# Attention values of a two-layer vision tower: projected in token rows and moved to their blocks by on-chip transfers

### Which function is being tuned?

```python
# layer 0, x of shape (64, 36, 192)
q, k, v = split(x @ w_qkv + b_qkv)            # each (b, n, 12, 16)
attn = softmax(mask(einsum('bihd,bjhd->bhij', q, k) * scale))
out = einsum('bhij,bjhd->bihd', attn, v).reshape(b, n, 192)
out = out @ w_proj + b_proj
# layer 1: v = heads(x @ Wv + bv); scores get relative-position terms
out = einsum('bhij,bhjd->bhid', softmax(scores), v)
```

### What does the change do?

`front_v` projects a tile's 108 rows at once: two matmuls (the two halves of the features) of 192 columns, the heads reordered so that the even heads come first. `copy_v` is one ScalarE copy of the pair's rows to `v_rows`. Six transfers (three images, two sides) on the queue of SyncE bring each image's rows to `v_sides`. A new `spread_v` on ScalarE copies each side from there into `vblk`. In layer 0 it stands at the end of the step, in layer 1 at the start of the next; layer 1's `copy_v` moves ahead of the exponentials.

```diff
-            def front_v(weights, banks, sides=(0, 1)):
+            def front_v(weights, n, sides=(0, 1)):
                 for u in sides:
-                    for b in range(GI):
-                        for c in range(2):
-                            rows = HC + c
-                            for h in range(2):
-                                heads = weights[0:rows, c, :].rearrange("p (k h d) -> p k h d", k=6, h=2)[:, :, h, :]
-                                last = nc.tensor.matmul(bk(banks[u])[64 * h:64 * h + NTOK, b * 96:(b + 1) * 96],
-                                                        xnT_a[0:rows, u, c, b * NTOK:(b + 1) * NTOK], heads,
-                                                        start=(c == 0), stop=(c == 1))
+                    for c in range(2):
+                        rows = HC + c
+                        last = nc.tensor.matmul(bk(n)[0:TT, u * C:(u + 1) * C].rearrange("p (h k d) -> p h k d", h=2, k=6),
+                                                xnT_a[0:rows, u, c, :],
+                                                weights[0:rows, c, :].rearrange("p (k h d) -> p h k d", k=6, h=2),
+                                                start=(c == 0), stop=(c == 1))
...
+            def move_v(at, s):
+                sp.wait_ge(sem["v_copied"], at + 1)
+                plain(sp)
+                sp.wait_ge(sem["vblk_ready"], at)
+                plain(sp)
+                for b in range(GI):
+                    for h in range(2):
+                        sp.dma_start(v_sides[s][64 * h:64 * h + NTOK, :, b * HC:(b + 1) * HC],
+                                     v_rows[s][b * NTOK:(b + 1) * NTOK, :, h * HC:(h + 1) * HC])\
+                            .then_inc(sem["v_moved"], 16)
...
             with sp.Fori(4, NP) as i:          # SyncE, layer 0
-                load_pixels(i)
+                load_pixels(i, 0)
+                move_v(i - 2, 0)
+                load_pixels(i, 1)
                 save_norm(i - 4)
...
             with sp.Fori(3, NP) as i:          # SyncE, layer 1
                 load_terms(i)
                 load_norm(i)
+                move_v(i + NP - 1, 1)
                 store_rows(i - 3)
...
-            def copy_v(at, banks):             # ScalarE
+            def copy_v(at, n, s):
                 act.wait_ge(sem["v_ps"], at + 1)
+                A.activation(v_rows[s], bk(n)[0:TT, 0:2 * C].rearrange("p (u c) -> p u c", u=2), ACT.Copy)\
+                    .then_inc(sem["v_copied"], 1)
+
+            def spread_v(at, s):
+                act.wait_ge(sem["v_moved"], 96 * (at + 1))
                 for h in range(2):
                     rows = slice(64 * h, 64 * h + NTOK)
                     last = A.activation(vblk[rows, :, :, 16 * h:16 * h + 16],
-                                        ps[rows, banks[0]:banks[1] + 1, 0:GI * 96]
-                                        .rearrange("p u (g d) -> p u g d", d=D), ACT.Copy)
+                                        v_sides[s][rows].rearrange("p u (g d) -> p u g d", d=D), ACT.Copy)
                 last.then_inc(sem["vblk_ready"], 1)
...
                     keep_qk(c)                 # ScalarE, end of a layer-0 step
+                if a is not None:
+                    spread_v(a, 0)
...
             def step1(n, a, b, c):             # ScalarE, layer 1
                 if b is not None:
+                    spread_v(NP + b, 1)
                     for m in range(3):
                         copy_turned(NP + b, m, TURN1)
...
                     copy_values(NP + b, 0)
                 if a is not None:
+                    copy_v(NP + a, V1, 1)
                     exponentials(NP + a, 1.0 / (3.0 * D) ** 0.5)
                 if c is not None:
                     copy_norm(4, c)
-                if a is not None:
-                    copy_v(NP + a, V1)
...
             def step1(a, b, c, idle=0):        # TensorE, layer 1
-                    pe.wait_ge(sem["vblk_ready"], NP + b + 1)
                     turn(NP + b, TURN1)
                 if a is not None:
                     pe.wait_ge(sem["load_xnT"], a * 16 + 16)
+                    if b is not None:
+                        pe.wait_ge(sem["v_copied"], NP + b + 1)
                     front_v(slab("v1"), V1, (0,))
                 if b is not None:
+                    pe.wait_ge(sem["vblk_ready"], NP + b + 1)
                     pe.wait_ge(sem["pT_ready"], 3 * (NP + b) + 3)
                     values(NP + b, 0)
```

More of the change, by code:

```diff
@@ L91, in build @@
             xn0 xn1 xn2 xn4 xnT_ps0 xnT_ps1 xnT_ps2 xnT_ps4 xnT0 xnT1 xnT2 xnT4
-            h0 h1 h2 h3 q_ps k_ps v_ps vblk_ready qz_ready kblk_ready s_ps biased biased2
+            h0 h1 h2 h3 q_ps k_ps v_ps v_copied v_moved vblk_ready qz_ready kblk_ready s_ps biased biased2
             row_max centred exped row_sum pn_ready pt_ps pT_ready o_ps oT_ready y_ps
@@ L201, in build @@
         f_oT = in_big(128, 2, 2, TT)
+        spare = x_sb.rearrange("p u x -> p (u x)")
+        v_rows = [in_big(TT, 2, C), spare[0:TT, 0:2 * C].rearrange("p (u c) -> p u c", u=2)]
+        v_sides = [in_big(SLOT, 2, GI * HC),
+                   spare[0:SLOT, 2 * C:2 * C + 2 * GI * HC].rearrange("p (u x) -> p u x", u=2)]
         rel_low = big[0:BP, 0:REL_LOW].rearrange("p (i r x) -> p i r x", i=NTOK, r=4)
@@ L275, in build @@
         norm_bank = {0: 2, 1: 7, 2: 6, 4: 6}
-        V0, V1 = (2, 3), (2, 3)
+        V0, V1 = 2, 2
         TURN0, TURN1, TURN_LAST = (6, 7, 2), (0, 1, 6), (6, 5, 2)
@@ L317, in _, with load_pixels, move_first @@
                 .then_inc(sem["side_tables"], 16)
[L319 to L326, removed]
+            def load_pixels(i, u):
+                before = (i - 1) * 2 + u
+                sp.wait_ge(sem["xg_ready"], before + 1)
+                plain(sp)
+                sp.wait_ge(sem["ssq_ready"], GI * (before + 1))
+                plain(sp)
+                sp.dma_start(x_sb[:, u, :], x_in[i * 2 + u]).then_inc(load_x[u], 16)
+            def move_v(at, s):
+                sp.wait_ge(sem["v_copied"], at + 1)
+                plain(sp)
+                sp.wait_ge(sem["vblk_ready"], at)
+                plain(sp)
+                for b in range(GI):
[3 more added lines that the diff above has]
+                            .then_inc(sem["v_moved"], 16)
+            def move_first(at, s):
+                sp.wait_ge(sem["v_copied"], at + 1)
+                for b in range(GI):
+                    for h in range(2):
+                        sp.dma_start(v_sides[s][64 * h:64 * h + NTOK, :, b * HC:(b + 1) * HC],
+                                     v_rows[s][b * NTOK:(b + 1) * NTOK, :, h * HC:(h + 1) * HC])\
+                            .then_inc(sem["v_moved"], 16)
             def save_norm(i):
@@ L332, in save_norm @@
                 sp.dma_start(saved[i], xnT_c[0:HC].rearrange("p u c t -> p (u c t)")).then_inc(sem["xnT_saved"], 16)
-            for i in range(1, 4):
-                load_pixels(i)
+            load_pixels(1, 0)
+            load_pixels(1, 1)
+            load_pixels(2, 0)
+            move_first(0, 0)
+            load_pixels(2, 1)
+            load_pixels(3, 0)
+            move_v(1, 0)
+            load_pixels(3, 1)
             with sp.Fori(4, NP) as i:
-                load_pixels(i)
+                load_pixels(i, 0)
+                move_v(i - 2, 0)
+                load_pixels(i, 1)
                 save_norm(i - 4)
-            for i in range(NP - 4, NP):
+            move_v(NP - 2, 0)
+            save_norm(NP - 4)
+            move_v(NP - 1, 0)
+            for i in range(NP - 3, NP):
                 save_norm(i)
@@ L389, in store_rows @@
                     .then_inc(sem["xn_stored"], 16)
[L391 to L394, removed]
+            for i in range(1, 3):
+                load_terms(i)
+                load_norm(i)
+                move_v(NP + i - 1, 1)
             with sp.Fori(3, NP) as i:
@@ L400, in _ @@
                 sp.dma_start(big[:, part], moe_in[:, part]).then_inc(sem["moe_weights"], 16)
+            move_v(2 * NP - 1, 1)
             store_rows(NP - 3)
@@ L482, in transpose_norm @@
                 last.then_inc(xnT_ps[k], 1)
-            def front_v(weights, banks, sides=(0, 1)):
+            def front_v(weights, n, sides=(0, 1)):
                 for u in sides:
-                    for b in range(GI):
-                        for c in range(2):
-                            rows = HC + c
-                            for h in range(2):
-                                heads = weights[0:rows, c, :].rearrange("p (k h d) -> p k h d", k=6, h=2)[:, :, h, :]
-                                last = nc.tensor.matmul(bk(banks[u])[64 * h:64 * h + NTOK, b * 96:(b + 1) * 96],
-                                                        xnT_a[0:rows, u, c, b * NTOK:(b + 1) * NTOK], heads,
-                                                        start=(c == 0), stop=(c == 1))
-                last.then_inc(sem["v_ps"], 1) if u else None
+                    for c in range(2):
```

(6 more changed lines are left out.)

### Where does the old version spend its time?

How to read it: one execution, slowest core, us unless ns; L and a number is a source line. 1 busy time by engine, 2 the same in 40 slices (tenths; PEclk the granted TensorE clock), 3 DMA queues, 4 the chain that set the end, 5 groups by cost and what they waited for, 6 DMA issues and landing times.

```text
span 656.5 us, 20618 instructions
## 1 busy us (share of the span) xinstructions
PE 599.3 (91%) x7960; PEld 534.1 (81%) x7961; DVE 411.5 (63%) x883; ACT 246.5 (38%) x668; POOL 265.2 (40%) x461
## 2 busy tenths in 40 slices
PE   8879899999999999998899777999998759999994
PEld 6768789898888988888777766799998539999994
DVE  4545767878768777765852583888887262443431
ACT  2333544536464454643433401455545202112110
POOL 3121644627254372734552001332441016766762
PEclk9959999999999999998999987999999759999998
DMA  7400011011110101000000054255554101112110
GB/s 253 157 23 21 23 31 43 11 40 30 30 40 10 40 15 36 10 10 2 13 0 22 4 186 136 59 168 154 159 172 118 31 10 45 47 56 60 52 45 12
DMA packets 22074, 38.97 MB, mean 59 GB/s; under 512 B 3542, under 2 KB 15998, under 8 KB 21902
## 3 DMA queue, kind: packets, MB, share of 16 engines
q1 hardware_dynamic: 18574, 29.40, 15.3%
q0 software_dynamic: 3024, 5.32, 2.8%
q10 hardware_dynamic: 432, 3.63, 1.5%
HBM read 27.57 MB, written 11.64 MB: 60 GB/s over the span
## 4 chain that ended last, share of the span: by engine, by line
PE 60%; DVE 13%; issue 8%; POOL 5%; DVEq 3%; ACT 2%; DMA 1%; SPq 0%; POOLq 0%; ACTq 0%
PE ps L428 7%; PE ps L412 7%; PE ps L508 7%; PE ps L909 6%; PE ps L458 5%; PE ps L923 4%; PE ps L437 4%; PE ps L492 3%; PE ps L480 2%; DVEq L1458 2%; PE ps L621 2%; DVE col L1002 2%; DVE big L1277 2%; PE ps L782 2%; PE ps L518 2%
## 5 line engine op out<-in xcount | busy, mean ns | idle before, releaser
L1787 POOL TENSOR_SCALAR col<-col 108x2 f32<-108x2 f32 x44 | 10.8, 246 | 153.1 <-DVE col L971 151.0
L909 PE MATMUL ps<-kT_all,big 96*128 96x128 f32 x504 | 60.6, 276 | 2.1 <-DVE big L1441 1.8
L909 PEld LDWEIGHTS ps<-kT_all,big 96*128 96x128 f32 x504 | 57.9, 191 | 4.4 <-DVE big L1441 3.8
L508 PE MATMUL ps<-kblk,qz 64*108 64x144 f32 x792 | 57.5, 299 | 1.4 <-DVE sc_a L1294 1.4
L1767 ACT ACTIVATE big<-ps 128x384 f32<-128x384 f32 x42 | 20.6, 490 | 100.1 <-PE ps L909 100.1
L508 PEld LDWEIGHTS ps<-kblk,qz 64*108 64x108 f32 x792 | 52.4, 179 | 4.7 <-DVE sc_a L1294 1.6
L492 PE MATMUL ps<-wc,xnT_a 96*36 96x96 f32 (+1 forms) x1056 | 52.7, 252 | 0.0
L458 PE MATMUL ps<-tokc,xg 128*108 128x192 f32 x264 | 49.2, 331 | 0.5 <-DVE xg L1031 0.5
L492 PEld LDWEIGHTS ps<-wc,xnT_a 96*36 96x36 f32 (+1 forms) x1056 | 46.8, 115 | 2.1 <-issue 0.2
L1518 ACT ACTIVATE pTa<-ps 100x432 f32<-100x432 f32 x66 | 30.3, 529 | 37.4 <-PE ps L518 37.2
L923 PE MATMUL ps<-big 128*128 x252 | 44.3, 326 | 0.0
(11 more groups left out here) (225 smaller groups left out, 1381.9 us busy)
## 6 DMA issues: line engine op xcount, KB each, us to landing
x_sb<-x_in SPq DMA_DIRECT2D x22, 324.0 KB, 2.9
big<-moe_in SPq DMA_DIRECT2D x8, 672.0 KB, 5.5
wc<-w_in ACTq DMA_DIRECT2D x1, 2833.5 KB, 9.7
rel_scratch<-big SPq DMA_DIRECT2D x6, 445.5 KB
xg<-rel_scratch SPq DMA_DIRECT2D x11, 243.0 KB
rel_scratch<-xnT_c SPq DMA_DIRECT2D x11, 162.0 KB, 2.0
xnT_a<-rel_scratch SPq DMA_DIRECT2D x11, 162.0 KB, 2.2
h_rows<-hres SPq DMA_DIRECT2D x11, 162.0 KB
```

Source lines behind the costliest of these rows:

```text
L508: last = nc.tensor.matmul(dst, q[rows, i0:i0 + TT], k[rows, :, j0:j0 + NTOK], start=(b == 0), stop=(b == GI - 1))
L909: last = nc.tensor.matmul(bank(u, m // 3)[:, m % 3 * TM:(m % 3 + 1) * TM], w1_now[0:HC + c, u, c, m * 128:(m + 1) * 128], mxT[0:HC + c, u, ...
```

### How fast was the old version?

| | before |
|---|---|
| median of 3 runs | 656.61 us (654.33 to 658.05) |
| profiled execution, its own time | 658.32 us |
| its span, and mean granted TensorE clock | 656.5 us, 0.955 |
| TensorE matmul busy | 599.3 us, 91% |
| VectorE busy | 411.5 us, 63% |
| ScalarE busy | 246.5 us, 38% |
| GpSimd busy | 265.2 us, 40% |
| chain of waits that ended last | TensorE 60%, VectorE 13%, issue 8%, GpSimd 5%, ScalarE 2% |
| value projection (24 matmuls a pair, 22 times) | 52.7 us of matmul |
| copies into `vblk` (two a pair) | 28.2 us of ScalarE |

### Did it help?

New time over old: 1.049, so slower.

| | before | after |
|---|---|---|
| median | 656.57 us (654.33 to 658.05) | 688.67 us (684.51 to 692.86) |
| ratio, with 95% interval | | 1.049 (1.042 to 1.056) |
| span of the profiled execution, mean granted clock | 656.5 us, 0.955 | 686.1 us, 0.929 |
| TensorE matmul busy | 599.3 us | 599.2 us |
| ScalarE busy | 246.5 us | 258.5 us |

The change made the kernel slower by 32 us in the median. The spans of the two profiled executions are 29.6 us apart, and the row for layer 1 holds 29.5 us of that, in ten steps. Layer 0 comes out even (281.3 and 281.1 us); a first copy that comes 3.0 us later and a stretch between the layers that is 2.7 us shorter nearly cancel.

What follows compares the result with a forecast made beforehand. The prediction took TensorE, running almost without a gap, to bound the first layer, and held that in the second TensorE doesn't wait on the projection. 656.6 + 3 (first layer) + 2 (second) gave about 662 us, range 653 to 674.

Steps and rivals of the forecast that it cites:

- the term for the second layer: Second layer: copy ahead of the exponentials and six transfers, each about 2.0 us to landing, put at 0.2 us a step, +2 us.
- 1.05 was forecast without its working: First layer, end of ScalarE's step: the spread pushes the turned copies, and so the value product, by about 1.05 us.
- the gain: First layer, TensorE: value projection as four matmuls of 192 columns, 1.53 us for 2.25, so 0.72 us a step goes.
- The sum for that layer, +3 us: First layer: 1.05 us of delay net of 0.72 is +0.33 us a step, over some ten steps +3 us.
- the second layer doesn't wait for its projection: Second layer: after the projection TensorE still waits 0.28 us for VectorE's normalized rows; a shorter projection mostly lengthens that wait.

### Why was the prediction wrong?

It forecast slower, 662 us, and the kernel took 688.67. The direction held; the size was off by nearly the whole of layer 1's loss.

**The main cause.** In the second layer the values of a pair now pass through a loop that each step must go round once: value product of the pair before, second half of the projection, copy, six transfers issued one after another, landing, spread, turned copies, value product. It takes 11.7 us, where the kernel before had steps of 9.48 us. (The spread copies the rows that have landed into the blocks that the value product reads; the turned copies bring it the transposed probabilities.) The issues alone are 4.96 us of it, at 0.78 to 0.83 us each. With two transfers a pair in place of six, the values of two of three images left out and the rest as it was, the steps took 9.70 us and the kernel 663.35 us. With the second layer put back alone it took 656.59 us, level with before.

**The step that failed** is the term for the second layer: 0.2 us a step, +2 us in eleven steps, for a copy moved ahead of the exponentials and six transfers that must be done before the next step's turned copies. It was 29.5 us in ten steps. Three things were wrong in it.

- The six transfers were counted by their landing, about 2.0 us. That size was right: the last one's issue and landing took 2.00 us. Their issues, one after another, were not counted at all. The row loads of that layer hold the queue for 0.34 us each. At that price the loop would be about 9.1 to 9.5 us, an estimate: five issues with the gaps between them would take 1.95 us in place of 4.18, and the last one's 2.00 us would stay or shorten with its issue by 0.44. That is about the 9.48 us that a step took before. These transfers took 0.78 us each, and the loop came out above.
- The loop was not summed. The prediction had the path from the copy to the next step's turned copies, but did not follow it round, through value product and projection back to the copy. Only such a sum shows that there is no slack: what is added to one member is added to every step. Transfers with less to move showed it: with one of two tiles the six issues were 0.39 us shorter and the step 0.46, with 32 of 36 rows 1.14 and 1.12 us.
- The clock was left out. Where TensorE waits in the loop, its granted clock fell in some steps. Before the step with a granted clock of 0.58 it had waited 4.28 us for the turned copies; in that step, mostly at the 1.2 GHz level, the scores took 4.66 us against 2.46 at 2.4 GHz, and the step 14.28 us. With two idle matmuls in the wait the steps at the lower clock went, but for the last, and the kernel took 682.56 us: about 6 us of the loss were the clock, 23 the loop. What decides in which steps it falls stays open: after a wait of 2.15 us one step kept a granted clock of 1.00, after one of 2.16 us the next had 0.86.

**What held.** The projection on whole rows took 1.61 us for 2.25; the forecast was 1.53, from the output projection, whose matmuls have the same shape. In the first layer the spread, placed between ScalarE's copies of the kept keys and the turned copies, cost TensorE a wait of 0.97 us, where 1.05 was forecast without its working. A step grew by 0.36 us where 0.33 was forecast. That it came so close is partly luck: the gain and the wait were each 0.08 us smaller than forecast, and the two errors cancelled. The sum for that layer, +3 us, did not show in the time: with the first layer alone changed the ratio was 1.001 (0.997 to 1.004). In that run the eight steps in the middle did grow by 2.9 us in all, but the first and the last step of that layer were shorter (26.97 us for 29.69 and 23.78 for 25.10), so from first to last value product it took 280.1 us for 281.3. Why the first step was shorter was not tried; in the kernel before, its projection ran at a granted clock of 0.66 and took 3.33 us, in the changed one at 1.00 and 1.61 us. That the second layer doesn't wait for its projection held too: with two transfers, the chain of waits in a steady step was that of before (scores, VectorE, normalized rows, output projection), and the shorter projection brought nothing: 9.70 us a step for 9.48.

The Trainium skill, page "DMA: Bandwidth & Descriptors", section "Rules for kernel authors", says to coalesce many small transfers, since under 64 KB one pays mostly overhead. The trace agrees: a transfer of 27 KB took 0.78 to 0.83 us to issue and 2.00 us to landing, no less than the 2.0 us of a 162 KB store. No run here tried fewer, larger transfers of all the rows.

### What carries over to other kernels?

When a change puts transfers between an engine's copy and the operand of a later product, follow the path from that product back to the next copy and sum all of it, issues one by one included: if it closes, its sum is a lower bound of the step, whatever the busy shares say. In the first layer nothing waited for the same six transfers in the 28.6 us step, since they had the rest of the step to land; in the second the step was shorter than the loop. Time taken off an engine that waits for another path brought nothing here, and the waits that the new path opened on TensorE cost about 6 us of clock on top.

### What did the runs show of the hardware?

One issue on SyncE's queue is not one price. Loads and stores between on-chip memory and DRAM of 162 to 324 KB held the queue for 0.33 to 0.37 us each; transfers of 27 KB within the on-chip memory held it 0.78 us (0.83 in the first layer). With 32 rows in place of 36 it was 0.59 us, with one run of 384 bytes a row in place of two 0.71 us. Four rows less of 36 took off more than half of the runs did, but what sets the 0.78 us was not found.
